# A walk table with one 32-bit number per chunk in a graph network's pair sums

### What does this kernel compute?

```python
h = jnp.maximum(_layernorm(x, axis=-1), 0.0)
x = x + _L0_gnn_ref(...)   # xj = w * h[src];  segment_sum(xj, dst)
...
x = x + _L1_gnn_ref(...)   # attention with a softmax over each node's edges
...
x = x + _L2_gnn_ref(...)   # five attention layers with edge attributes
...
x = x + _L3_gnn_ref(...)   # 12 steps: segment_sum(h[src], dst) / deg, then an MLP
```

### What does the change do?

The table holds one number per chunk, `(place * 256) << 5 | turn`, instead of two ten-bit numbers packed into one word. Two VectorE instructions take the place of three when the table is made. TensorE's queue loads eight words instead of four per eight chunks, and takes a number apart with one shift and one mask.

```diff
-        walk = sb("walk", [1, NC2 // 2], I32)
+        walk = sb("walk", [1, NC2], I32)
...
-        c.step(dve.scalar_tensor_tensor(ids[:, 1, :], ids[:, 3, :], 32.0, ids[:, 0, :], ALU.mult, ALU.add))
-        c.step(dve.tensor_scalar(ids[:, 2, :], ids[:, 1, :], 1.0, None, ALU.add))
-        twos = ids[:, 2, :].rearrange("p (j k) -> p j k", k=2)
-        c.step(dve.scalar_tensor_tensor(g.walk[:], twos[:, :, 1], 1024.0, twos[:, :, 0], ALU.mult, ALU.add))
+        c.step(dve.scalar_tensor_tensor(ids[:, 1, :], ids[:, 3, :], 64.0 * P, ids[:, 0, :], ALU.mult, ALU.add))
+        c.step(dve.tensor_scalar(g.walk[:], ids[:, 1, :], 1.0, None, ALU.add))
...
-                g.walk[:, r // 2:(r + n) // 2], engines=[mybir.EngineType.PE], min_val=0, max_val=1024 * 1024 - 1,
-                skip_runtime_bounds_check_because="two ten-bit numbers made from chunk counts")
+                g.walk[:, r:r + n], engines=[mybir.EngineType.PE], min_val=0, max_val=(REGION + USED) * 32,
+                skip_runtime_bounds_check_because="a place of 256 columns and the half row's number, made from chunk counts")
             for ch in range(r, r + n):
-                pair = packed[(ch - r) // 2]
-                word = (pair >> 10) & 1023 if ch % 2 else pair & 1023
-                at = nc.s_assert_within((word & 992) << 3, 0, REGION + USED - 2 * P,
+                word = packed[ch - r]
+                at = nc.s_assert_within(word >> 5, 0, REGION + USED - 2 * P,
```

### Where does the old version spend its time?

The page is one execution under the profiler, slowest core; times in us unless marked ns, Lnnn a source line. Parts: engine busy times, 40 slices in busy tenths (PEclk is TensorE's granted clock), DMA queues, the critical chain, the costliest instruction groups (busy, mean ns, idle before and its releaser), DMA issues. The chain is left out here.

```text
span 2393.5 us, 40312 instructions
## 1 busy us (share of the span) xinstructions
PE 1839.0 (77%) x11437; PEld 1296.4 (54%) x11444; DVE 1483.6 (62%) x3990; ACT 442.7 (18%) x872; POOL 1286.9 (54%) x1290
## 2 busy tenths in 40 slices
PE   6556599878856787687777777687768776999998
PEld 3243355532255685575566655575557554666665
DVE  8878688488697884885468644974378444222222
ACT  0131142467752000000010001000100002222221
POOL 2777778770056675777747774777476770000000
PEclk9999999988968898898788977897879787999999
DMA  4000000030011121222211221122124220000000
GB/s 126 2 1 1 12 8 9 9 124 29 1 36 45 47 53 40 56 54 53 53 42 52 54 54 42 52 53 54 40 54 158 53 54 11 0 0 0 0 0 11
DMA packets 56387, 92.42 MB, mean 39 GB/s; under 512 B 25917, under 2 KB 40361, under 8 KB 55498
## 3 DMA queue, kind: packets, MB, share of 16 engines
q0 software_dynamic: 40768, 63.28, 10.5%
q1 hardware_dynamic: 15498, 27.55, 3.3%
HBM read 75.38 MB, written 15.29 MB: 38 GB/s over the span
## 5 line engine op out<-in xcount | busy, mean ns | idle before, releaser
L1606 POOL DMA_INDIRECT arena<-node_rows,idx x894 | 852.4, 953 | 389.9 <-issue 193.5
L1454 PE MATMUL ps<-arena,scratch 128*128 128x145 f32 x3720 | 652.4, 330 | 177.4 <-issue 84.3
L1454 PEld LDWEIGHTS ps<-arena,scratch 128*128 128x128 f32 x3720 | 563.3, 214 | 268.7 <-issue 263.0
L1558 DVE TENSOR_SCALAR scratch<-lane,rec,logits 128x128 f32<-128x128 f32 x1860 | 525.3, 362 | 275.2 <-PE ps L1454 269.7
L2103 PE MATMUL ps<-arena,h_sb 128*128 128x512 f32 (+1 forms) x720 | 256.3, 514 | 0.0
L692 POOL DMA_INDIRECT sorted_edges<-rec,idx x177 | 203.5, 1150 | 56.8 <-issue 53.3
L506 POOL DMA_INDIRECT paired_edges<-attr_part,idx x167 | 175.7, 1052 | 87.9 <-issue 50.0
L2103 PEld LDWEIGHTS ps<-arena,h_sb 128*128 128x128 f32 x720 | 136.5, 191 | 115.0 <-issue 114.9
L1411 PE MATMUL ps<-scratch,arena 128*128 128x80 bf16 x2880 | 155.6, 213 | 47.0 <-DVE scratch L1495 27.5
L1411 PEld LDWEIGHTS ps<-scratch,arena 128*128 x2880 | 139.3, 105 | 63.1 <-issue 56.7
L2189 DVE TENSOR_TENSOR arena<-ps,arena 128x512 f32<-128x512 f32 (+1 forms) x36 | 21.3, 592 | 227.5 <-PE ps L2103 227.5
(11 more groups left out here) (393 smaller groups left out, 2145.9 us busy)
## 6 DMA issues: line engine op xcount, KB each, us to landing
arena<-node_rows,idx POOLq DMA_INDIRECT x930
edge_counts<-arena SPq DMA_DIRECT2D x1, 6400.0 KB, 19.7
arena<-edge_counts SPq DMA_DIRECT2D x1, 6400.0 KB, 19.8
sorted_edges<-rec,idx POOLq DMA_INDIRECT x177
paired_edges<-attr_part,idx POOLq DMA_INDIRECT x167
node_rows<-h_sb SPq DMA_DIRECT2D x12, 192.0 KB, 2.0
sorted_edges<-rec SPq DMA_DIRECT2D x1, 2112.0 KB, 11.5
rec<-sorted_edges SPq DMA_DIRECT2D x1, 2112.0 KB, 7.8
```

Of the source, the lines that this page charges most:

```text
L1454: mm = pe.matmul(g.ps[:, bass.ds(at + hd * g.HEAD, STEP)], hot[:, c % HOTS, hd, :], ring[:, c % SLOTS, :], start=False, stop=True, skip_gr ...
L1558: last = dve.tensor_scalar(hot[:, k, hd, :], g.lane[:], g.rec[:, ch, R_DLO:R_DLO + 1], lg[:, ch, hd:hd + 1], ALU.is_equal, ALU.mult)
L1606: pool.indirect_dma_start(ring[:, ch % SLOTS, 0:D], None, g.table, bass.IndirectOffsetOnAxis(ap=g.idx[:, 0, ch:ch + 1], axis=0)).then_inc( ...
```

### What were the times without the change?

| | us |
|---|---|
| median of 3 runs | 2391.34 (2391.27 to 2396.25) |
| the profiled execution | 2395.3 |
| its span | 2393.5 |
| TensorE matmul busy | 1839.0 (77%) |
| VectorE busy | 1483.6 (62%) |
| GpSimd busy | 1286.9 (54%) |
| L758, products of the pair loop, busy | 145.7 |
| L729, first one-hot of a group, idle before it | 29.8 |

### Faster or slower?

The edit saved 0.5% of the run time.

The changed kernel takes 2383.67 us (median of 9 runs, 2379.46 to 2388.28), the kernel before 2393.8 us beside it (9 runs). The ratio is 0.995, with an interval of 0.9941 to 0.9959: 0.5%, or about 12 us (0.005 x 2393.8); the two medians lie 10.1 us apart.

The account below looks back on a forecast made before the run. The pair loop, paced by a ring of waits over two groups, bounds the kernel: 8 to 11 us saved, against 1 to 3 for longer loads and under 1 from table work, gives 2383.5 us, range 2375 to 2392; faster 0.66.

Parts of the forecast that it names:

- The loop's time goes to the end whole: Pair loop, 152.5 us for 67 groups: everything behind hangs on its end, so what the loop loses, the kernel loses.
- A ring over two groups sets the pace, not a full engine: Pair loop: VectorE about 1.9 us, 0.42 to the first load, TensorE 2.1, and back: 4.5 us, neither engine full.
- The head falls by 0.1 us, perhaps 0.2: Ready one-hots to a group's first weight load, 0.42 us: the even first chunk loses one scalar op of 0.1 us.
- The gaps inside a group give 0.15 us: TensorE's two idle gaps at odd chunks, of which 0.21 us is shown, give about 0.15 us together.
- the gross gain: Pair loop: 0.25 to 0.35 us off 4.5, 0.12 to 0.17 a group, 8 to 11 us over 67 groups.
- Longer table loads cost 1 to 3 us: TensorE's queue: 34 table loads fetch eight words, not four; perhaps 0.1 us more each, partly hidden.
- The outcome named as the strongest on the slow side: Eight-word loads take double or more, exposed in every second group's head, 11 us and up; register ops hidden: 2398 us; slower 0.12.

### Why was the prediction right, and where its sizes were off?

The main cause: the change takes 670 of 938 plain scalar operations (register arithmetic on the table's numbers) out of TensorE's queue in the pair loop, and these stood in a ring of waits that set the loop's pace. With the operations alone put back, table and loads as changed, the loop went from 140.7 to 154.5 us and the kernel's ratio to the one before was 1.0006 (0.9997 to 1.0016): nothing of the 0.5% gain was left.

- **The loop's time goes to the end whole: right, as far as the noise allows.** The loop fell by 11.8 us; what follows it took 1958.8 us before and 1958.4 after, though it varied from 1958.4 to 1964.0 us between single executions of kernels that are the same there. The whole kernel became 9.8 to 14.1 us faster by the ratio's interval.
- **A ring over two groups sets the pace, not a full engine: right.** One turn is VectorE's one-hots for a group, the head (from ready one-hots to TensorE's first weight load), TensorE's part, and the step back to VectorE (0.05 us assumed). Before: 1.89 + 0.42 + 2.12 + 0.05 = 4.48 us, and two groups took 4.48 (340.03 to 344.51). After: 1.89 + 0.25 + 1.98 + 0.05 = 4.17, and they took 4.17 (341.55 to 345.72). These sums must come out, because TensorE's part is read as what is left until VectorE's next start; that the ring costs time was shown by cutting it. The kernel before with a third buffer, all its operations kept, took 139.5 us for the loop instead of 152.5.
- **The head falls by 0.1 us, perhaps 0.2: 0.17 measured.** The price of about 0.1 us an operation held (0.085), but the count was one short: the first chunk of a group loses two operations, not one, because I overlooked the one on the product's line. With the operations of the first chunks alone put back, 134 of the 670, the head was 0.43 us again and the loop 6.8 us longer than in the changed kernel.
- **The gaps inside a group give 0.15 us: right size.** They closed fully: a group's weight loads took 1.73 us before and 1.59 after, and TensorE's part went from 2.12 to 1.98 us. With the 536 operations of the other three chunks alone put back it was 2.14. Those cost 8.3 us, more than this 0.16 us explains (67 groups are 33.5 turns; x 0.16 = 5.4); the other 2.9 us are not assigned. VectorE's operations were partly longer in that run (0.74 against 0.69 us), which may be a part.
- **The mis-sized term is the gross gain: 8 to 11 us predicted, 13.8 measured** (all operations put back, against the changed kernel). The turn shown fell by 0.31 us, inside the 0.25 to 0.35 that the prediction added up; that is 10.4 us over 33.5 turns. What makes up the rest is open.
- **Longer table loads cost 1 to 3 us: not shown.** With the plain operations of before and the longer loads the loop took 154.5 us against 152.5, one execution each; the kernel's ratio cannot be told from 1, and the fused operation of each chunk was longer too (67 against 50 ns). What is shown is that most of the load stays hidden: it went from 332 to 612 ns at the median, near the doubling that was feared, and 0.28 us x 34 would be 9.5 us. One load ran from 344.5 to 345.1 us, and the head behind it was 0.25 us all the same. The outcome named as the strongest on the slow side, 2398 us, needed that load exposed and the operations hidden; the opposite held. Its sum was also off: 11 us on 2391.34 are 2402, not 2398.

The net gain of the profiled loop, 11.8 us, is 13.8 less the 2.0 that stay unexplained; the forecast was about 8. That the predicted 2383.5 us met the measured 2383.67 so closely is partly luck: the gain was larger than forecast, and the kernel before stood at 2393.8 us in the later runs, above the 2391.34 that the forecast started from.

The row of a scalar operation shows 32 ns, but two of them moved the head by 0.17 us. On this the Trainium skill ("Perfetto Trace Analysis", Per-engine timelines, Sequencer-only Instruction) says that the profiler reports only the execution of such an instruction, not its fetch and decode or its wait. This trace fits that, with 0.085 us an operation in the head against 32 ns shown; no run here shows what the rest is spent on.

### What carries over to other kernels?

When two engines hand buffers back and forth and both show idle time, add up one turn of the ring from the timeline: every step that starts on another's signal belongs to it. Scalar work that stood in TensorE's queue behind the wait for data was paid in that ring here: about 51 ns an operation in front of a group's first product, against about 15 ns for those in front of the other three, by one execution each. Fewer operations there or one more buffer each gave about the same here (0.995 and 0.9944), so look at both before choosing.

### What had not been expected

- A load of eight words into registers took 612 ns at the median, one of four 332 ns, and one of a single word (on ScalarE's queue, before) 278 ns. The length does not follow the words alone: the last load of the kernel before, of two words, took 539 ns, and the last of the changed kernel, of four, 334.
- With two operations added to each group's first chunk alone, the starts of weight loads became uneven, 2.53 and 1.97 us apart (341.12, 343.65, 345.62), where the changed kernel ran at an even 2.09 in that stretch: the groups go round the ring in pairs. The changed kernel does so too in an earlier stretch, where VectorE's groups start 1.95 and 2.22 us apart (299.70, 301.65, 303.87); two groups still take 4.17 us.
